# All ternary tiles written out, and a new order of the work at the seam to the second attention

**Profile.** One profiled execution on the slowest core, in us unless ns is written; L12 is line 12 of the kernel. 1 busy time (PEld: TensorE's weight loads), 2 busy tenths in 40 slices (PEclk: granted clock), 3 DMA queues, 4 the chain that ended last, 5 costly groups with the idle time before them and its releaser, 6 DMA issues.

```text
span 2059.5 us, 44547 instructions
## 1 busy us (share of the span) xinstructions
PE 1955.5 (95%) x14044; PEld 1484.6 (72%) x14044; DVE 1325.7 (64%) x4065; ACT 1044.1 (51%) x2717; POOL 790.7 (38%) x1437
## 2 busy tenths in 40 slices
PE   5999999999999799999978999999999999999998
PEld 4788888888887444444337888888888876788776
DVE  4777777777776677777764565565555565454475
ACT  3677767667777534445433454444544443222242
POOL 2454545545456544544541212222122213232254
PEclk8999999999999899999998999999999999999999
DMA  6131122113114445576542111212112136222131
GB/s 191 40 132 63 59 80 96 59 59 117 59 57 175 142 115 129 131 177 163 137 97 89 43 42 54 71 41 83 41 52 73 42 113 204 94 102 81 57 128 42
DMA packets 184066, 192.17 MB, mean 93 GB/s; under 512 B 96240, under 2 KB 106480, under 8 KB 183936
## 3 DMA queue, kind: packets, MB, share of 16 engines
q1 hardware_dynamic: 183936, 190.66, 29.7%
HBM read 136.08 MB, written 33.57 MB: 82 GB/s over the span
## 4 chain that ended last, share of the span: by engine, by line
PE 77%; DVE 9%; issue 5%; POOL 3%; ACT 3%; DMA 2%; DVEq 0%; POOLq 0%; SPq 0%; ACTq 0%
PE bank L1007 19%; PE bank L996 17%; PE bank L2472 12%; PE bank L1064 7%; PE bank L1669 6%; PE bank L1077 4%; PE bank L1047 4%; PE bank L1682 2%; PE bank L987 2%; DMA b_xqT<-b_xq 1%; DVE c_probs L786 1%; DVE b_hpart L1577 1%; POOL b_hround L1423 1%; PE bank L2378 1%; DVE c_pT L795 1%
## 5 line engine op out<-in xcount | busy, mean ns | idle before, releaser
L496 POOL TENSOR_SCALAR a_probs<-a_probs,a_rinv 128x256 f32<-128x256 f32 x512 | 237.5, 482 | 283.9 <-DVE a_rinv L802 283.9
L617 ACT ACTIVATE a_probs<-a_probs,a_negm 128x256 f32<-128x256 f32 x512 | 254.6, 502 | 117.0 <-DVE a_negm L786 116.3
L496 POOL TENSOR_SCALAR c_probs<-c_probs,c_rinv 128x256 f32<-128x256 f32 x128 | 67.1, 534 | 396.9 <-DVE c_rinv L802 396.9
L786 DVE CUSTOM_DVE_ANT_0 a_probs<-bank,a_mbias 128x256 f32<-128x256 f32 x512 | 191.7, 417 | 6.3 <-PE bank L1047 4.3
L2472 PE MATMUL bank<-m_xnT,m_s 128*128 128x512 f32 x768 | 187.3, 395 | 2.7 <-DVE m_hid L2213 2.7
L1478 ACT ACTIVATE b_gate<-bank,b_xs 128x512 f32<-128x512 f32 x128 | 87.4, 683 | 197.4 <-PE bank L1669 193.0
L795 DVE COPY a_pT<-bank 128x512 f32<-128x512 f32 x128 | 88.3, 690 | 141.8 <-PE bank L1064 141.7
L617 ACT ACTIVATE c_probs<-c_probs,c_negm 128x256 f32<-128x256 f32 x256 | 127.4, 502 | 90.0 <-DVE c_negm L786 90.0
L2472 PEld LDWEIGHTS bank<-m_xnT,m_s 128*128 128x128 f32 x768 | 144.5, 190 | 34.2 <-DVE m_hid L2213 3.1
L1064 PE MATMUL bank<-a_ident,a_probs 128*128 128x128 f32 x1024 | 155.9, 275 | 13.9 <-POOL a_probs L496 7.0
L1669 PE MATMUL bank<-b_wg,b_xqT 128*128 128x512 bf16 x512 | 133.4, 383 | 12.7 <-DMA b_xqT<-b_xq 12.4
(11 more groups left out here) (279 smaller groups left out, 4420.3 us busy)
## 6 DMA issues: line engine op xcount, KB each, us to landing
m_ew<-in_L_ffn_w_dram SPq DMA_DIRECT2D x24, 512.0 KB, 8.5
a_cbuf<-in_ctx_dram SPq DMA_DIRECT2D x16, 512.0 KB, 5.9
a_xbuf<-in_x_dram SPq DMA_DIRECT2D x16, 512.0 KB, 5.7
a_resb<-in_x_dram SPq DMA_DIRECT2D x16, 512.0 KB, 3.8
x<-a_resb SPq DMA_DIRECT2D x16, 512.0 KB, 2.8
b_xbuf<-x SPq DMA_DIRECT2D x32, 256.0 KB, 2.8
b_resb<-x SPq DMA_DIRECT2D x32, 256.0 KB, 3.0
x<-b_resb SPq DMA_DIRECT2D x32, 256.0 KB, 2.0
```

The source lines that it names most:

```text
L496: last = nc.gpsimd.tensor_scalar(pr, pr, rinv[:, s, r:r + 1], 0.0, ALU.mult, ALU.add)
L617: nc.scalar.activation(pr, pr, ACT.Exp, bias=negm[:, s, h % 2, t:t + 1], scale=-1.0, accum_out=ssum[:, s, QT * (h % 2) + t:QT * (h % 2) + ...
L786: nc.vector.tensor_tensor_reduce(out=probs[:, s, h % 2, t], in0=s_bank[h][:, t * SEQ:(t + 1) * SEQ], in1=mbias[:, el.par], scale=-sm_scale ...
```

**Old kernel.**

| what | us |
|---|---|
| time of the runs, median | 2060.87 |
| the profiled execution's own time | 2061.22 |
| span of its profile | 2059.5 |
| TensorE busy (PE) | 1955.5 |
| VectorE busy (DVE) | 1325.7 |
| ScalarE busy (ACT) | 1044.1 |
| GpSimd busy (POOL) | 790.7 |
| TensorE busy in 721 to 860 us (139 us of tiles, mostly the loop) | 136.34 |
| TensorE busy in 860 to 1040 us (180 us of tiles, written out) | 172.02 |
| TensorE busy in 1040 to 1080 us (40 us) | 26.20 |
| TensorE busy in 1100 to 1120 us (20 us) | 14.53 |
| TensorE busy in 1140 to 1177 us (37 us of attention c) | 36.27 |

**Task.**

```python
# first layer, feed-forward: x = x + bitlinear(silu(bitlinear(n, w_gate)) * bitlinear(n, w_up), w_down)
def _weight_quant(w):
    scale = 1.0 / jnp.clip(jnp.mean(jnp.abs(w)), 1e-05)
    return jnp.clip(jnp.round(w * scale), -1.0, 1.0) / scale          # -1, 0, 1 times one scale
def _act_quant(x):
    scale = 127.0 / jnp.clip(jnp.max(jnp.abs(x), axis=-1, keepdims=True), 1e-05)
    return jnp.clip(jnp.round(x * scale), -128.0, 127.0) / scale      # one scale a row
# second layer, attention of 8 heads of 64; media is the context, 256 tokens a sequence
xn = _layernorm(x, ln_g, ln_b)
q, kv = xn @ Wq, media @ Wkv
k, v = jnp.split(kv, 2, axis=-1)
sim = einsum('bhid,bhjd->bhij', q * scale, k), masked
out = (softmax(sim) @ v) @ Wo
```

**Patch.**

- All 32 tiles of phase b are written out, on every engine (`each_tile` in place of `run_elements`).
- Loads and preparation of phase c's weights begin 10 tiles earlier; VectorE makes the low parts in quarters, one a tile from tile 12 to 27, where it made halves from tile 21 to 28.
- In each tile ScalarE takes the first half of the integers before the first gate, and the second half after the second gate. VectorE takes the scale of the next rows after the first chunk (it was the second), and the row statistics after the output rows and four tiles ahead.
- At the seam the order of units on TensorE was tc0 tc1 tx0 tx1 v0 v1 k0, last down products, k1 q0 q1, scores. It becomes tc0 tc1 tx0 tx1 k0, last down products, q0 v0, scores, v1 k1 q1. Phase c's row statistics move from beside tile 30 to tile 29, the units' copies on ScalarE go in two parts around the second half of the last integers, and the units' low parts on VectorE go ahead of the last output rows.

```diff
@@ attention_phase
     if prior:
-        PROLOGUE = ["tc0", "tc1", "tx0", "tx1", "v0", "v1", "k0", "k1", "q0", "q1"]
+        PROLOGUE = ["tc0", "tc1", "tx0", "tx1", "k0", "q0", "v0", "v1", "k1", "q1"]
@@ sync_between: loads at tiles 4 to 13 in place of 14 to 23
-        if 14 <= tile < 22:
-            load_weight(sp, MADE[(tile - 14) // 2], (tile - 14) % 2)
+        if 4 <= tile < 12:
+            load_weight(sp, MADE[(tile - 4) // 2], (tile - 4) % 2)
@@ scalar_beside, scalar_units
-        elif 20 <= tile < 24:
-            hi_of_weight(act, MADE[tile - 20])
-
-    def scalar_units(act):
-
-        for u in PROLOGUE[:6]:
+        elif 10 <= tile < 14:
+            hi_of_weight(act, MADE[tile - 10])
+
+    def scalar_units(act, part):
+
+        for u in PROLOGUE[:2] if part == 0 else PROLOGUE[2:5]:
             hi_of(act, Element(0, 0, batches), u)
@@ scalar
+        start = Element(0, 0, batches)
+        if prior:
+            hi_of(act, start, "q0")
+            hi_of(act, start, "v0")
+            exps(start, 0, 0)
+            exps(start, 0, 1)
+            hi_of(act, start, "v1")
+            exps(start, 0, 2)
+            exps(start, 0, 3)
+            hi_of(act, start, "k1")
+            hi_of(act, start, "q1")
@@ vector_beside
-        if 21 <= tile < 29:
-            lo_of_weight(dve, MADE[(tile - 21) // 2], (tile - 21) % 2)
+        if 12 <= tile < 28:
+            lo_of_weight(dve, MADE[(tile - 12) // KC], (tile - 12) % KC)
         elif tile == 29:
+            row_stats(dve, Element(0, 0, batches))
+        elif tile == 30:
             mask_bias(dve, Element(0, 0, batches))
-        elif tile == 30:
-            row_stats(dve, Element(0, 0, batches))
-        elif tile == 31:
-            for u in PROLOGUE[:7]:
-                lo_of(dve, Element(0, 0, batches), u)
+
+    def vector_units(dve):
+
+        for u in PROLOGUE[:5]:
+            lo_of(dve, Element(0, 0, batches), u)
@@ vector
+        if prior:
+            lo_of(dve, start, "q0")
+            row_stats(dve, Element(0, 1, batches))
+            for h in range(4):
+                scores_out(start, 0, h)
+            recip(start, 0, 0)
+            lo_of(dve, start, "k1")
+            recip(start, 0, 1)
+            lo_of(dve, start, "q1")
@@ tensor_beside, tensor_units
-        if tile == 18:
+        if tile == 8:
             query_bias(pe)
-        elif tile == 31:
-            use(pe, Element(0, 0, batches), "k0")
...
-        for u in PROLOGUE[:6]:
-            if u == "v0":
+        for u in PROLOGUE[:5]:
+            if u == "k0":
                 pe.wait_ge(w_lo, 4)
             use(pe, Element(0, 0, batches), u)
@@ tensor
         if prior:
+            for u in PROLOGUE[5:7]:
+                use(pe, Element(0, 0, batches), u)
+            pe.wait_ge(*prior.gone["all"])
+            scores(Element(0, 0, batches), 0)
             for u in PROLOGUE[7:]:
                 use(pe, Element(0, 0, batches), u)
-            pe.wait_ge(*prior.gone["all"])
@@ ternary_ffn_phase
-    AHEAD = 18
+
+    def each_tile(iteration):
+        for n in range(tiles):
+            iteration(Element(n // 2, n % 2, tiles))
@@ its scalar
         def iteration(el):
-            for half in range(HALVES):
-                if el.has(1):
-                    silus(el.plus(1), [half])
-                integers_h(el, half)
+            integers_h(el, 0)
             if el.has(1):
-                silus(el.plus(1), range(HALVES, NC))
-            if beside and number(el) == tiles - 1:
-                beside.scalar_units(act)
+                silus(el.plus(1), [0, 1])
+            if beside and el.n == tiles - 1:
+                beside.scalar_units(act, 0)
+            integers_h(el, 1)
+            if el.has(1):
+                silus(el.plus(1), range(2, NC))
+            if beside and el.n == tiles - 1:
+                beside.scalar_units(act, 1)
@@ its vector
                     .then_inc(h_done, 1)
+                if steady and c == 0 and el.has(1):
+                    x_scale(dve, el.plus(1))
                 if c > 0:
                     largest(c - 1)
...
-                if steady and c == 1 and el.has(1):
-                    x_scale(dve, el.plus(1))
-                if steady and c == 2 and el.has(2):
-                    row_stats(dve, el.plus(2))
...
         def iteration(el):
             if el.has(1):
                 hidden(el.plus(1))
-            if beside and number(el):
+            if beside and el.n == tiles - 1:
+                beside.vector_units(dve)
+            rows_out(el)
+            if el.has(4):
+                row_stats(dve, el.plus(4))
+            if beside and el.n:
                 beside.vector_beside(dve, el.n)
-            rows_out(el)
```

More of the change, by code:

```diff
@@ L354, in sync_between @@
     def sync_between(sp, tile):
-        if tile == 14:
+        if tile == 4:
             load_columns(sp)
-        if 14 <= tile < 22:
-            load_weight(sp, MADE[(tile - 14) // 2], (tile - 14) % 2)
-        elif tile == 22:
+        if 4 <= tile < 12:
+            load_weight(sp, MADE[(tile - 4) // 2], (tile - 4) % 2)
+        elif tile == 12:
             load_first(sp, cbuf[0][:], ctx_in, 0, c_loaded)
-        elif tile == 23:
+        elif tile == 13:
             load_masks(sp)
@@ L479, in gpsimd_beside @@
     def gpsimd_beside(pool, tile):
-        if tile == 16:
+        if tile == 6:
             gpsimd_constants(pool)
@@ L589, in scalar_beside @@
     def scalar_beside(act, tile):
-        if tile == 18:
+        if tile == 8:
             bias_column(act)
-        elif tile == 19:
+        elif tile == 9:
             gain_weight(act)
-        elif 20 <= tile < 24:
-            hi_of_weight(act, MADE[tile - 20])
-    def scalar_units(act):
-        for u in PROLOGUE[:6]:
+        elif 10 <= tile < 14:
+            hi_of_weight(act, MADE[tile - 10])
+    def scalar_units(act, part):
+        for u in PROLOGUE[:2] if part == 0 else PROLOGUE[2:5]:
             hi_of(act, Element(0, 0, batches), u)
@@ L641, in attn_hi_after @@
                     attn_hi(ge, g)
[L643 to L649, removed]
+        start = Element(0, 0, batches)
[9 more added lines that the diff above has]
+            hi_of(act, start, "q1")
+        else:
+            for u in PROLOGUE:
+                if u in WEIGHTS:
+                    hi_of_weight(act, u)
+                else:
+                    hi_of(act, start, u)
+            for h in range(4):
+                exps(start, 0, h)
         def quad_of_16(el, q):
@@ L697, in scalar, with lo_of_weight @@
         attn_hi(Element(0, batches - 1, batches), GROUPS - 1)
-    def lo_of_weight(dve, name, half=None):
+    def lo_of_weight(dve, name, piece=None):
         n, _, stage, w = WEIGHTS[name]
         hi, lo = (w[:, part].rearrange("p k n -> p (k n)") for part in (HI, LO))
-        cut = slice(0, KC * DIM) if half is None else slice(half * KC * DIM // 2, (half + 1) * KC * DIM // 2)
+        cut = slice(0, KC * DIM) if piece is None else slice(piece * DIM, (piece + 1) * DIM)
         dve.wait_ge(w_hi, n + 1)
         last = nc.vector.tensor_tensor(lo[:, cut], stage[:, cut], hi[:, cut].bitcast(F32), ALU.subtract)
-        if half == 0:
+        if piece is not None and piece < KC - 1:
             return
@@ L832, in attn_lo_after @@
                     attn_lo(ge, g)
[L834 to L848, removed]
+        start = Element(0, 0, batches)
+        if prior:
+            lo_of(dve, start, "q0")
+            row_stats(dve, Element(0, 1, batches))
+            for h in range(4):
+                scores_out(start, 0, h)
[3 more added lines that the diff above has]
+            lo_of(dve, start, "q1")
+        else:
+            row_stats(dve, start)
+            for u in PROLOGUE:
+                if u in WEIGHTS:
+                    lo_of_weight(dve, u)
+                else:
+                    lo_of(dve, start, u)
+            mask_bias(dve, start)
+            row_stats(dve, Element(0, 1, batches))
+            for h in range(4):
+                scores_out(start, 0, h)
+            recip(start, 0, 0)
         def lows_of_slot_behind(el, q, j):
@@ L1092, in tensor @@
                     use(pe, Element(0, 0, batches), u)
-        scores(Element(0, 0, batches), 0)
+            scores(Element(0, 0, batches), 0)
         def iteration(el):
@@ L1128, in attention_phase @@
     phase.scalar_beside, phase.scalar_units, phase.vector_beside = scalar_beside, scalar_units, vector_beside
+    phase.vector_units = vector_units
     phase.tensor_beside, phase.tensor_units = tensor_beside, tensor_units
@@ L1349, in iteration @@
             sp.dma_start(dst, resb[:, el.par]).then_inc(stored[el.par], 16)
-        run_elements(sp, tiles, iteration, ahead=AHEAD)
+        each_tile(iteration)
         if beside:
@@ L1441, in iteration @@
                 round_h(el.plus(1))
-        run_elements(pool, tiles, iteration, ahead=AHEAD)
+        each_tile(iteration)
     def integer(act, n, c):
@@ L1492, in iteration @@
```

(21 more changed lines are left out.)

**Outcome.** The edit saved 1.8% of the run time.

The kernel after takes 2025.10 us, the median of 4 runs (2024.02 to 2025.38), against 2060.41 us for the kernel before beside it. The ratio is 0.9824, 95% interval 0.9808 to 0.9840: it is faster by 35.3 us. The forecast of 2044 us, 2034 to 2056 us, had the direction and half the size.

The account below looks back on a forecast made before the run. TensorE was taken as the limit, its idle time as all that could be won: 14 us at the seam plus 6 in the tiles, less 3, so 17 us less, 2044 us, 8 times in 10 between 2034 and 2056 us.

Parts of the forecast that it names:

- The gain in the tiles: Ternary tiles: earlier scale, statistics four tiles ahead and quarter weight remainders return 6 of 11.5 us of TensorE's waits.
- TensorE's listed waits in the tiles: In 348 us of ternary tiles, TensorE waits 7.0 us for transposed quantised rows and 4.5 us for transposed hidden rows.
- the whole group: Ternary tiles: earlier scale, statistics four tiles ahead and quarter weight remainders together should return 6 us of waits.
- The seam: Passage to the second attention: TensorE's two idle times and the slowed clock behind them give back 14 us.
- the first wait: Seam: TensorE idles 10.64 us before the first transpose of the normalised rows; 8 us of it come back.
- the second: Seam: TensorE idles 5.27 us during the softmax of the first scores; 4 us of it come back.
- the clock: Behind the seam's long gap: 20 us at mean granted clock 0.80 lose some 4 us; 2 us come back.
- 3 us of allowance: Seam: second element's rows load only after the last store, their statistics precede the scores' reduction on VectorE; costs 3 us.
- The way to the other side: Tiles: ScalarE's integers before the first gate delay TensorE 1 us in each of 31 tiles; 2071 us; slower, chance 0.08.

**Why the prediction was wrong.**

The main cause of the 35.3 us is a ring of dependences among GpSimd, ScalarE and VectorE in the ternary tiles, which the change cut by taking row statistics half a tile earlier. Tiles 0 to 30 took 337.1 us before and 317.4 us after; with the statistics alone put back in their old place they took 336.5 us, and the kernel 2044.9 us against 2025.1. The seam to the second attention gave nearly as much, 15.3 us, and there the prediction was right.

- **The gain in the tiles: foreseen as 6 us, measured as 19.6 us.** This is the step that failed. The prediction took TensorE's listed waits in the tiles, 7.0 and 4.5 us, as all that could be won there, and about half of that as likely. Two measures in the kernel before said more. A tile needs 3.45 us of down and 6.91 us of gate and up products, 10.36 us; 30 tiles of that are 311 us, and they took 337.1, of which a block of small bias products and its wait hold some 5 us. That leaves some 21 us. And in most tiles with weights prepared beside them, the chain of waits ran through rounding, gate, hidden rows, statistics, normalising and rounding again, with no TensorE in it, in 11.37 us for one such tile. After the change nearly every tile takes TensorE's own 10.36 us.
- **Why the listed waits fell short.** A busy record can hide waiting. TensorE was busy 334.2 us of 348 before and 325.7 us of 330 after, in nearly the same work, with products whose records are equally long (380 to 383 ns on average, though they start 216 ns apart). A wait at the end of a block that is shorter than the difference lies under the last record: in the kernel before, the block behind a tile's down products started 3.66 us after them, where they need 3.45, and no idle time was listed. So up to 8.5 us of the gain stood in the profile as busy time.
- **Why the statistics mattered.** The prediction named them, and credited the whole group (scale, statistics, quarters of the weight remainders) without a chain. GpSimd's list has normalising ahead of rounding. In 28 tiles it waited 21.0 us for the statistics before the change, and 55.4 us with the statistics alone put back, and then rounded at once; now it has normalised by the time the maximum comes, and waits 36.4 us for that.
- **What is not shown: the share of each part.** In the kernel before, the chain did not keep to the ring everywhere: in the first half of the hardware loop (742 to 804 us) it went through TensorE, the late scale of the next rows and their transpose, and not through the statistics, and it took that way five times more between 860 and 1060 us. The earlier scale acts on this way, but it was never put back alone; on top of late statistics a late scale cost 4.7 us. With the statistics alone put back, tiles 2 to 7 took 56.3 us, against 53.8 before, and tiles 20 to 30 110.0 against 115.9, so the equal totals are in part chance. The statistics are needed for all of the gain. That they would have brought it without the other parts is not shown.
- **Other parts of the change in the tiles.** Written-out tiles alone, on the kernel before, gave nothing measurable (2056.9 us, ratio 0.9991, 0.9978 to 1.0004; its tiles took 336.1 us). Halves of the weight remainders beside tiles 21 to 28 in place of quarters left tiles 20 to 30 at 104.1 us against 104.6; that kernel took 4.3 us more all the same, outside these tiles, and why is open. ScalarE's old order left the tiles within 1.5 us.
- **The seam: foreseen as 14 us (8 of the first wait, 4 of the second, 2 of the clock), less 3 us of allowance, measured as 15.3 us.** This was right. The first wait fell from 10.64 to 2.08 us, by 8.6; the second from 5.27 to none, with a new one of 1.40 us, so 3.9 came back. The stretch at half the full clock shrank from some 13.6 to 3.4 us: the value products took 2.5 us less and the transposes of the rows 0.7 us less, the first key products 1.6 us more, so some 1.7 us came back. The old order of units put back alone brought the 5.27 us back and 5.8 us in all. The allowance of 3 us was not needed: the second element's statistics ran at 1069.84 us, before the first scores were reduced (1071.40 us), and while values and second keys and queries held TensorE busy.
- **The way to the other side.** Integers ahead of the first gate were said to cost up to 31 us. Here they cost nothing that stands clear of the spread: ScalarE's old order took 2023.5 us against 2025.1. The mechanism exists: with the statistics late, TensorE waited 9.7 us for gates. It needs a late rounding, and the same change made the rounding early.
- **2.4 us behind the seam were not foreseen.** They lie past the first block of 48 key and query products behind it, where the instructions are the same. In the profiles of the six experiments this stretch took 933.8 to 936.7 us, in no order that follows their edits, against 937.1 before and 934.7 after. So they are no effect that can be put down to the change.

**What to carry to other kernels.**

Before counting waits, compare the period of a repeated stage with the work of its busiest engine in it; the difference is what can be won, and here it was some 21 us, of which 19.6 came, where the listed waits made 11.5. Then follow the chain of waits through one period, in each part of the stage, as the loop and the tiles with weights beside them had different chains here: if it comes back to its start without the busy engine, it is a ring, and moving one small instruction of it (0.9 us of row statistics) out of an in-order list's way can be worth its excess in every period. Put each moved piece back alone, and compare the periods one by one and not only their sum. An order that is harmless in one kernel can stall another: judge it with the lateness of its inputs, as the gates showed.

**What the runs showed of the hardware.**

- In the kernel before, the first half of a rounding on GpSimd that started at 987.57 us took 2.07 us, where the median is 1.12 us. VectorE's subtraction for the low parts, with two inputs from SBUF, had begun at 987.43 us and took 1.21 us, so its end came 1.07 us after the rounding's start:

```profile
987.43 1.21 DVE L704 TENSOR_TENSOR c_wv<-c_raw_wv,c_wv 128x1024 fp32r<-128x1024 f32 x1
```

- The Trainium skill, "SBUF — State Buffer", Summary: rules for kernel authors, says that when a VectorE instruction with two inputs from SBUF meets a GpSimd instruction that reads SBUF, the second one to issue "fully blocks" until the first has finished. By that rule the trace agrees: 1.07 us of waiting and 1.12 us of work make 2.19 us, against 2.07 us measured.
- In the kernel before, this delay of some 0.9 us stood in the ring, in the tile of 11.37 us. Once the ring was cut it was absorbed: with halves beside tiles 21 to 28 again, a half of a rounding took up to 2.08 us, and these tiles took no longer.
